# Norm and transposes for the experts inside the last cross-attention batch, and an earlier issue of the self output weights

**Trace summary.** How to read it: one execution, slowest core, us unless ns; L and a number is a source line. 1 busy time by engine, 2 the same in 40 slices (tenths; PEclk the granted TensorE clock), 3 DMA queues, 4 the chain that set the end, 5 groups by cost and what they waited for, 6 DMA issues and landing times. The chain is left out here.

```text
span 976.3 us, 22463 instructions
## 1 busy us (share of the span) xinstructions
PE 899.5 (92%) x8720; PEld 431.5 (44%) x8728; DVE 791.5 (81%) x1737; ACT 588.8 (60%) x684; POOL 180.4 (18%) x291
## 2 busy tenths in 40 slices
PE   4569999999699999999999999999999997999998
PEld 2235555555123333232333332333333326888887
DVE  7747777776789999999999999999999905655555
ACT  4314554445047778888878888888887895322221
POOL 2446564546300000000000000000000004200000
PEclk9789999999569999999999999999999995999999
DMA  6734777877672423233333333232324000000000
GB/s 175 236 103 153 249 239 242 240 234 225 144 273 42 84 42 72 54 69 57 70 56 65 62 59 67 53 73 55 71 48 78 2 2 0 1 12 1 11 11 11
DMA packets 60281, 91.37 MB, mean 94 GB/s; under 512 B 8864, under 2 KB 45216, under 8 KB 59800
## 3 DMA queue, kind: packets, MB, share of 16 engines
q1 hardware_dynamic: 60184, 90.04, 35.9%
HBM read 50.46 MB, written 37.98 MB: 91 GB/s over the span
## 5 line engine op out<-in xcount | busy, mean ns | idle before, releaser
L1407 ACT ACTIVATE x_probs<-S 128x1024 f32<-128x1024 f32 (+1 forms) x416 | 423.8, 1025 | 130.5 <-PE S L1316 117.6
L1447 DVE TENSOR_REDUCE x_pmax<-ring 128x1 f32<-128x512 f32 x768 | 475.5, 679 | 11.4 <-PE ring L1256 7.2
L1287 PE MATMUL U<-x_probs,x_v 128*9 128x256 f32 (+1 forms) x3328 | 259.3, 384 | 8.5 <-ACT x_u L1398 8.1
L1316 PE MATMUL S<-x_q,x_k 54*128 54x256 bf16 (+1 forms) x1664 | 251.4, 279 | 0.0
L1256 PE MATMUL ring<-x_k,x_q 51*128 51x512 bf16 x768 | 228.7, 395 | 12.0 <-DVE x_pmax L1447 9.4
L1316 PEld LDWEIGHTS S<-x_q,x_k 54*128 54x128 bf16 (+1 forms) x1664 | 86.7, 95 | 161.2 <-issue 85.3
L1256 PEld LDWEIGHTS ring<-x_k,x_q 51*128 51x128 bf16 x768 | 71.8, 95 | 84.2 <-DVE x_pmax L1447 74.4
L960 ACT ACTIVATE s_probs<-S 128x1024 f32<-128x1024 f32 x64 | 51.7, 811 | 80.3 <-PE S L890 79.3
L1287 PEld LDWEIGHTS U<-x_probs,x_v 128*9 128x9 f32 (+1 forms) x3328 | 50.2, 88 | 112.6 <-issue 67.2
L1678 ACT ACTIVATE e_silu<-S 128x512 f32<-128x512 f32 x64 | 38.3, 598 | 101.0 <-PE S L1613 99.6
L1421 POOL TENSOR_TENSOR x_mparts<-x_nmax,x_zero 128x8 bf16<-128x8 f32 x32 | 6.4, 201 | 485.9 <-DVE x_nmax L1457 485.9
(11 more groups left out here) (186 smaller groups left out, 923.0 us busy)
## 6 DMA issues: line engine op xcount, KB each, us to landing
scr_ks<-c_k SPq DMA_DIRECT2D x48, 400.2 KB, 7.3
x_k<-scr_ks SPq DMA_DIRECT2D x64, 300.2 KB
scr_v<-c_v SPq DMA_DIRECT2D x8, 936.0 KB, 8.9
x_v<-scr_v SPq DMA_DIRECT2D x32, 234.0 KB, 4.8
c_ctx<-in_ctxT SPq DMA_DIRECT2D x8, 800.5 KB, 6.0
e_wd<-scr_ks_self SPq DMA_DIRECT2D x8, 384.0 KB, 4.5
scr_qs<-xn SPq DMA_DIRECT2D x48, 64.0 KB, 2.9
x_q<-scr_qs SPq DMA_DIRECT2D x64, 48.0 KB
```

Of the source, the lines that this page charges most:

```text
L1287: mm = pe.matmul(U[32 * t:32 * t + VW, 0:T], vv[g][0:m, kt, t, :], probs[0:m, (g * KT + kt) % 4, par, j * T:(j + 1) * T], start=(kt == 0), ...
L1316: return pe.matmul(S[0:m, u % 2, par, j * T:(j + 1) * T], kb[g][rows, j, kt * P:kt * P + m], qb[g][rows, j, :], start=True, stop=True)
L1407: act.activation(probs[0:m, u % 4, :, :], S[0:m, u % 2, :, :], ACT.Exp)\
L1447: dve.tensor_reduce(pmax[i][:, par, TT * j + qt, c:c + 1], ring[r][:], AX.X, ALU.max).then_inc(drained, 1)
```

**Starting point.**

- median of three runs (lowest to highest): 978.47 us (977.98 to 982.64)
- the profiled execution's own time: 978.08 us
- its span in the trace: 976.3 us
- busy in the span: TensorE / VectorE / ScalarE / GpSimd: 92% / 81% / 60% / 18%
- self attention, column scores: 64.9 us to the barrier before 249.1 us
- cross attention: 249.1 to 809.1 us
- experts: 809.1 us to the end
- TensorE busy in 760 to 800 us; ScalarE busy: 38.02 of 40 us; 36.34 of 40 us
- TensorE busy in 800 to 820 us: 13.42 of 20 us
- granted TensorE clock, 809 to 828 us; 829 us on: 0.50; 1.00

**Task.**

```python
B, T, D, H, S2, E, F, K = 8, 256, 128, 16, 1601, 8, 256, 2
x = x + self_attention(_layernorm(x))
x = x + cross_attention(_layernorm(x), ctx_1024, weights)

xf = _layernorm(x).reshape(-1, d)
logits = xf @ gate_w.T
scores = softmax(logits, axis=-1)
topk_w, topk_idx = jax.lax.top_k(scores, K)
topk_w = topk_w / (topk_w.sum(axis=-1, keepdims=True) + 1e-20)
cw = zeros((n, e)).at[arange(n)[:, None], topk_idx].add(topk_w)
h = silu(einsum('nd,edf->enf', xf, w_gate)) * einsum('nd,edf->enf', xf, w_up)
outs = einsum('enf,efd->end', h, w_down)
x = x + einsum('ne,end->nd', cw, outs)
```

**Modification.** The root of the first 14 tiles moves from ScalarE to GpSimd (a power of -0.5), the norm of these tiles to VectorE at key tile 6 of group 2 of the last cross batch, and the transposes of three chunks (12 tiles) to TensorE as jobs at key tiles 0, 5 and 8 of group 3, with VectorE's copies of them. The expert stage norms two tiles and transposes one chunk; its logits are made of chunks 0 and 1 first. ScalarE and GpSimd take the split of the tokens (x_part) for chunks 1 to 3 beside the products of the first chunk, and the split of the experts' weights runs two ahead in place of three. At the start of self attention the output weights are issued first and the maxima rows last.

```diff
+def norm_tiles(dve, nm, x, xn, tiles):
+    for t in tiles:
+        dve.tensor_scalar(xn[:, t, :], x[:, t, :], nm.mv[:, t, 0:1], nm.rs[:, t, 1:2],
+                          ALU.subtract, ALU.mult).then_inc(nm.ready, 1)
+
+
+def norm_pool_root(pool, nm, tiles):
+
+    o = slice(tiles[0], tiles[-1] + 1)
+    pool.wait_ge(nm.stats, 1 + tiles[-1] + 1)
+    pool.tensor_tensor(nm.rs[:, o, 0], nm.mv[:, o, 1], nm.offset[:, o], ALU.add).then_inc(nm.shifted, 1)
+    pool.wait_ge(nm.shifted, 1)
+    pool.tensor_tensor(nm.rs[:, o, 1], nm.rs[:, o, 0], nm.power[:, o], ALU.pow).then_inc(nm.rooted, 1)
...
                 load_values(0, 0)
                 store_parts(sp, operands, N // 2, 1, stacks.stored, [(2, None, 0), (1, None, 0)])
-                maxima_rows(SA, 0)
+                sp.dma_start(wo[:], io["swo"]).then_inc(wo_in, 16)
                 load_self_operands(sp, scr, stacks, 1, 1)
                 load_values(1, 1)
-                sp.dma_start(wo[:], io["swo"]).then_inc(wo_in, 16)
+                maxima_rows(SA, 0)
                 sp.wait_ge(stacks.stored[1], 16 * 2 * NPROD)
...
+TURNS = [(3, 0), (3, 5), (3, 8)]
...
+    if last and (g, kt) in TURNS:
+        jobs.append(("normed", TURNS.index((g, kt))))
...
+                                elif kind == "normed":
+                                    pe.wait_ge(next_norm.ready, CT * (a + 1))
+                                    pe.wait_ge(drained, use + k - 2)
+                                    for n in range(CT):
+                                        mm = pe.transpose(ring[r][:, n * P:(n + 1) * P],
+                                                          xn[:, CT * a + n, :], ident[:])
+                                    mm.then_inc(filled, 1)
...
                 evacuate(G - 1, B * UNITS, NG - 2)
-                norm_scalar_root(act, next_norm, EARLY_TILES)
...
                 with pool.Fori(2, NG) as group:
                     split(group)
+                norm_pool_root(pool, next_norm, EARLY_TILES)
...
+                                elif kind == "normed":
+                                    dve.wait_ge(filled, use + k + 1)
+                                    dve.tensor_copy(xnT[:, a * CK:(a + 1) * CK], ring[r][:])\
+                                       .then_inc(drained, 1)
...
+                            if last and (g, kt) == (2, 6):
+                                dve.wait_ge(next_norm.rooted, 1)
+                                dve.wait_ge(stacks.stored[0], 16 * NPROD * B)
+                                norm_tiles(dve, next_norm, x, xn, EARLY_TILES)
...
-        AHEAD = 3
+        AHEAD = 2
...
-                norm_tensor(pe, nm, xn, ident, banks[5:7], 0)
-                for c in range(NC):
-                    if c + 1 < NC:
-                        norm_tensor(pe, nm, xn, ident, banks[5:7], c + 1)
-                    pe.wait_ge(nm.out, c + 1)
-                    if c == 0:
-                        pe.wait_ge(w_in, 16 * 5)
+                def logits_of(c):
                     for t in range(CT * c, CT * (c + 1)):
                         mm = pe.matmul(banks[7][:, t * E:(t + 1) * E], xnT[:, t * P:(t + 1) * P], wr[:],
                                        start=True, stop=True, skip_group_check=True)
-                mm.then_inc(logits, 1)
+                    return mm
+
+                pe.wait_ge(w_in, 16 * 5)
+                logits_of(0)
+                logits_of(1)
+                pe.wait_ge(nm.ready, NT)
+                for n in range(CT):
+                    mm = pe.transpose(banks[6][:, n * P:(n + 1) * P], xn[:, NT - CT + n, :], ident[:])
+                mm.then_inc(nm.turned, 1)
+                logits_of(2)
+                pe.wait_ge(nm.out, 1)
+                logits_of(NC - 1).then_inc(logits, 1)
...
+                def round_x(c):
+                    act.copy(x_p[0][:, c * CK:(c + 1) * CK], xnT[:, c * CK:(c + 1) * CK]).then_inc(x_first, 1)
+
                 norm_scalar_root(act, nm, LAST_TILES)
                 act.wait_ge(w_in, 16 * 5)
-                for c in range(NC):
-                    if c < AHEAD:
-                        split_weights(c)
-                    act.wait_ge(nm.turned, c + 1)
-                    act.copy(x_p[0][:, c * CK:(c + 1) * CK], banks[5 + c % 2]).then_inc(x_first, 1)
-                    norm_scalar_out(act, nm, banks[5:7], xnT, c)
+                split_weights(0)
+                round_x(0)
+                act.wait_ge(nm.turned, 1)
+                act.copy(xnT[:, (NC - 1) * CK:], banks[6]).then_inc(nm.out, 1)
+                split_weights(1)
                 act.wait_ge(shifted, 1)
                 act.activation(r["p"][:], r["p"][:], ACT.Exp).then_inc(exped, 1)
...
                         if first and k % FT == 0 and k // FT + AHEAD < E:
                             split_weights(k // FT + AHEAD)
+                        if first and k % FT and k // FT + 1 < NC:
+                            if k // FT + 1 == NC - 1:
+                                act.wait_ge(nm.out, 1)
+                            round_x(k // FT + 1)
...
+                split_weights(0)
+                split_x(0)
+                split_weights(1)
+                for e in range(2, E):
                     split_weights(e)
+                    if e - 1 < NC:
+                        split_x(e - 1)
...
                 norm_aggregate(dve, nm, LAST_TILES)
-                norm_vector(dve, nm, x, xn, 2)
+                dve.wait_ge(nm.rooted, 2)
+                dve.reciprocal(nm.rs[:, NT - TT:, 1], nm.rs[:, NT - TT:, 0]).then_inc(nm.rooted, 1)
+                dve.wait_ge(nm.rooted, 3)
+                norm_tiles(dve, nm, x, xn, LAST_TILES)
```

More of the change, by code:

```diff
@@ L308, in __init__ @@
         self.eps = ctx.enter_context(nc.sbuf_tensor(tag + "eps", [P, 1], F32))
-        self.counted, self.stats, self.rooted, self.ready, self.turned, self.out = sems(
-            nc, ctx, " ".join(tag + n for n in "counted_s stats_s rooted_s ready_s turned_s out_s".split()))
+        self.offset, self.power = (ctx.enter_context(nc.sbuf_tensor(tag + n, [P, NT], F32))
+                                   for n in ("offset", "power"))
+        self.counted, self.stats, self.rooted, self.ready, self.turned, self.out, self.shifted = sems(
+            nc, ctx, " ".join(tag + n for n in "counted_s stats_s rooted_s ready_s turned_s out_s "
+                                               "shifted_s".split()))
 def norm_stats(dve, nm, x, b):
@@ L1150, in over_batches, with cross_attention_stage @@
         batch(b, b == 0, b == B - 1)
-def cross_attention_stage(nc, io, scr, ring, S4, U, x, stacks, ident, identb, context, queries,
+def cross_attention_stage(nc, io, scr, ring, S4, U, x, xn, xnT, stacks, ident, identb, context, queries,
                           next_norm, experts):
@@ L1429, in split @@
                         .then_inc(msplit, 1)
-                pool.memset(zero[:], 0.0).then_inc(set_up, 1)
+                for tile, value in ((zero, 0.0), (next_norm.offset, EPS), (next_norm.power, -0.5)):
+                    pool.memset(tile[:], value).then_inc(set_up, 1)
                 queries.pool_root(pool, B - 1)
@@ L1434, in _ @@
                 queries.pool_bias(pool, x, B - 1)
-                pool.wait_ge(set_up, 1)
+                pool.wait_ge(set_up, 3)
                 split(0)
@@ L1692, in split_weights, with split_x @@
                                            parts[0][:, e, :].bitcast(F32), ALU.subtract).then_inc(w_second, 1)
-                for c in range(NC):
-                    if c < AHEAD:
-                        split_weights(c)
+                def split_x(c):
                     o = slice(c * CK, (c + 1) * CK)
                     pool.wait_ge(x_first, c + 1)
-                    pool.wait_ge(nm.out, c + 1)
                     pool.tensor_tensor(x_p[1][:, o], xnT[:, o], x_p[0][:, o].bitcast(F32), ALU.subtract)\
                         .then_inc(x_second, 1)
-                for e in range(AHEAD, E):
+                split_weights(0)
+                split_x(0)
+                split_weights(1)
+                for e in range(2, E):
                     split_weights(e)
+                    if e - 1 < NC:
+                        split_x(e - 1)
             @block.vector
@@ L1838, in decoder_layer @@
                                  mask, cross_stacks, ident, identb, context, queries)
-            cross_attention_stage(nc, io, scr, ring, S4[:], U, x, cross_stacks, ident, identb, context,
+            cross_attention_stage(nc, io, scr, ring, S4[:], U, x, xn, xnT, cross_stacks, ident, identb, context,
                                   queries, expert_norm, experts)
```

**Outcome.** New time over old: 0.9898, so faster.

The changed kernel takes 969.13 us (968.57 to 969.70), against 978.55 us for the kernel before in the runs beside it: ratio 0.9898, 95% interval 0.9874 to 0.9922, 9.4 us faster. The profiled execution took 969.36 us, with a span of 967.6 us (before 976.3 us). The rows that answer to those shown of before follow.

A forecast was written before the change was run, and what follows sets the result against it. Two places on the path to the end change, self attention's start and the experts' start, and the last cross batch pays: 4 + 5.9 - 0.5 - 1.8 = 7.6 us faster, 970.9 us, between 966.5 and 975.0 us.

The forecast's parts named there:

- The earlier start of self attention: Start of self attention: output weights issued at about 51.5 us start the stage 4.3 us sooner; 4 us carried to the end.
- the landing of the maxima rows: Start of self attention: maxima rows issued by 58.2 us, estimated to land near 60.5 us.
- The logits sooner: Start of the experts: VectorE takes the logits at 817.7 us instead of 823.64 us, 5.9 us sooner.
- The table load of ScalarE behind the barrier: Start of the experts: ScalarE's root may pay for a table load, but TensorE is still busy then.
- The transposes in the last cross batch: Last cross batch: twelve transposes on nearly full TensorE take about 2.2 us with overlap; 1.8 us charged.
- The norm of 14 tiles: Last cross batch: VectorE is idle there, so its 5.8 us cost nothing.
- The clock around the experts: Experts: clock, at half until 829 us, may return as late as before, costing up to 2 us; 0.5 us charged.

**Why the prediction was right in sum, and where its terms were off.**

The prediction said 7.6 us faster, 970.9 us, from 4 us at the start of self attention, 5.9 us at the logits, less 1.8 us for the transposes in the cross batch and 0.5 us for the clock. The measured time is 969.13 us against 978.55 us, 9.4 us faster. The sum held; its split did not, and that the sum came near was in part luck: the first part was forecast 3.1 us too small, the other three together (3.6 us) 1.4 us too large.

**Main cause.** Three quarters of the gain come from the order of a few DMA issues at the start of self attention (the output weights issued at about 51 us in place of 60.87 us), not from the norm and the transposes. With only this reordering the kernel took 971.08 us against 978.42 us (ratio 0.9927, 0.9912 to 0.9942). With only the experts' part it took 976.75 us against 978.42 us (ratio 0.9978, 0.9964 to 0.9992). By their ratios the two gain 7.1 and 2.2 us, which within their intervals add up to the change's 9.4 us.

**The earlier start of self attention, forecast as 4.3 us with 4 us carried to the end: 4.7 us and 7.1 us, right in the wait that goes away, wrong in what follows it.** The output weights, issued last at 60.87 us, had held TensorE until 64.91 us. With the reordering alone the column scores start at 60.25 us, 4.66 us sooner; with the weights alone moved, the maxima rows kept ahead of the second batch's operands, they start at 60.37 us and the kernel took 973.09 us against 978.42 us (ratio 0.9938, 0.9923 to 0.9953). All of it carries to the end, as said. The new start is not set by the landing of the maxima rows, as the prediction had it (near 60.5 us): with the reordering alone the transfers were over by 59.5 us, and TensorE went to the scores straight from the products for the context's keys, which took 4.42 us at mostly half clock in place of 2.93 us. That 4.66 us came so near 4.3 us is luck. Missed was the clock. Before, TensorE stood idle from 59.0 to 64.9 us, and then ran at 0.50 of its clock (1.2 GHz) until about 71 us. In the changed kernel TensorE goes on from the context's keys to the scores with hardly a pause; the clock has a shorter stretch at half there (mean 0.70 in 56 to 60 us, 0.75 in 60 to 62 us) and is at 1.00 (2.4 GHz) from 62 us on. So with the reordering alone the gain grows to 6.41 us by the end of the first batch. That the clock does this was shown by itself: with the old order and 24 matmuls of no use before the wait, the clock stayed at 1.00 through 64 to 72 us, the first batch took 28.25 us from its column scores in place of 30.23 us, and the kernel took 976.56 us against 978.42 us (ratio 0.9984, 0.9974 to 0.9994). Another 0.9 us is seen in the cross stage's first part (249.2 to 304.4 us in the kernel before), where the half clock ended 33 us behind the stage's first statistics in place of 37 us. It is not shown to belong to the reordering: two kernels with the old order (only the experts' part; TensorE kept busy during the wait) also had the clock back after 33 us and that part 1.0 to 1.1 us shorter than in the kernel before. Why it varies stays open.

**The logits sooner, forecast as 5.9 us: right, 6.4 us.** VectorE's copy of the logits came 7.82 us behind its first instruction of the stage in place of 14.20 us. The table load of ScalarE behind the barrier was where the prediction put it and cost nothing, as TensorE was still at the logits of the first two chunks.

**The transposes in the last cross batch, forecast as 1.8 us: 1.4 us.** Each group of four takes 0.66 us, and between two landmarks around them in the trace (two reciprocals of the last batch's sums, 776.05 and 800.63 us against 782.73 and 805.95 us) the changed kernel takes 24.58 us and the kernel before 23.22 us, 1.36 us more for all three. The norm of 14 tiles took 3.68 us on an idle VectorE and cost nothing, as said (forecast as 5.8 us).

**The clock around the experts, forecast as 0.5 us: about 2.2 us, in places that the prediction didn't name.** It had charged for a half clock that might last as long as before; that did not come: the clock was back 2.9 us behind the logits' copy (at 815.3 us) in place of 5.3 us (at 828.9 us). But at the end of the cross stage the clock fell to half ahead of the last projection, which took 1.22 us in place of 0.71 us. And it fell a second time at 825 us, after TensorE had waited 2.31 us for the routing chain. With ten extra matmuls in that wait the clock stayed at 1.00, and the stretch from the logits' copy to the end took 153.49 us in place of 155.15 us, 1.66 us less. That kernel's time, 968.21 us against 977.55 us (ratio 0.9901, 0.9884 to 0.9917), does not show it, as the changed kernel has 0.9898 (0.9874 to 0.9922).

**The step that was missing: the routing chain on VectorE.** The prediction took the work behind the logits as unchanged. It became 2.5 us longer (155.15 against 152.66 us; the 1.66 us of the second fall of the clock are in it), and this ate more than half of the difference between 6.4 us and what the experts' part gave. The routing chain is the row of small VectorE steps that turn the logits into the weights of the chosen experts. The change moved GpSimd's splits of the tokens from ahead of the logits to beside the chain, and steps of the chain that read two SBUF inputs waited for GpSimd: 0.95, 0.79 and 1.33 us in place of 0.29, 0.29 and 0.72 us in the kernel before. (The first and the third ended behind a split of the tokens, the second behind a split of the weights that follows the first at once.) The chain grew from 10.04 to 10.94 us (elsewhere it had become 0.9 us shorter, where its two hidden units no longer waited for products), TensorE's wait grew from 0.98 to 2.31 us, and the clock fell. With the tokens' splits, and ScalarE's rounding ahead of them, put three experts later the steps took 0.29, 0.29 and 0.72 us, TensorE waited 0.93 us, the clock stayed at 1.00, and from the logits' copy to the end it took 152.77 us, practically the old 152.66 us. That kernel took 966.33 us against 977.55 us (ratio 0.9880, 0.9863 to 0.9896), an interval that overlaps the changed kernel's, so the cause is shown by the trace and not by the times. ScalarE's share in it was not tried apart.

The experts' part adds up, in the traces, as 6.4 gained, less 1.4 for the transposes, 0.5 for the half clock at the last projection and 2.5 behind the logits: 2.0 us, against 2.2 us measured with it alone.

The Trainium skill says on the page "SBUF — State Buffer", section "Who interferes with whom", that a VectorE instruction with two SBUF inputs contends with a GpSimd instruction that reads SBUF, and that a reduction does not. The trace agrees: the two-input steps ended 0.14 to 0.15 us behind GpSimd's instructions, and a TENSOR_REDUCE at 819.96 us, inside a GpSimd instruction of 819.73 to 820.51 us, took its usual 0.29 us.

**What to carry to other kernels.**

A queue that issues in order and waits in its middle makes everything behind that wait late (here the output weights went out at 60.87 us in place of about 51 us): issue first what is ready and awaited, last what is awaited by the queue itself. When an idle stretch of TensorE goes away, count the half clock that followed it as well; here that was 1.8 to 2.0 us beside 4.7 us of wait. When work is taken off the head of a stage and put "beside" what follows, look at which engine pair it now overlaps: GpSimd's splits beside a VectorE chain of small two-input steps cost 2.5 us of the 6.4 us that the move had gained.

**What the runs showed of the hardware.**

- More work made a kernel faster: 24 matmuls of no use during a wait of 5.9 us took off 1.6 us (ratio 0.9984, 0.9974 to 0.9994), as the granted clock stayed at 1.00 in place of 0.50.
- At the start of the cross stage the granted clock was at 0.50 in all of the eight kernels traced, and was back 33 us behind the stage's first statistics in five, 35 us in one and 37 us in two (the kernel before and the one with only the weights moved). The stage's first part (249.2 to 304.4 us in the kernel before) took 54.1 to 54.4 us in the first six and 55.2 and 55.3 us in the two.
- A wait of 2.31 us, behind a stretch with TensorE busy 1.86 of 4 us, was followed by a second fall of the clock; with 0.93 us of wait in the same place, busy 3.07 of 4 us, there was none.
- A power (ALU pow) of 14 elements on each of 128 partitions took 2.60 us on GpSimd, beside 0.22 us for the addition before it.
